# Causal attention: the diagonal blocks of the turned probabilities masked by a select on GpSimd, values half a round later

## The edit

The mask matmuls on ST are left out. GpSimd instead sets the entries of `pT` in which the key lies behind the query to zero, after the exponential, by one `affine_select` a round, in the 16 rounds of 24 whose unit lies on the diagonal (`CUTS`: rounds 0 to 7 and 16 to 23). `values` waits for them and moves from the first round of the next unit to its second. What stands between the rounds is placed anew: turns, output turns, projections and input turns mostly one round earlier, the work on `part` six rounds later, and GpSimd's normalisation is spread over the rounds, its gain one step later, the norm's variance on VectorE too.

```diff
-        TURN_AT = {1: "q1", 3: "k1", 5: "m1", 11: "m0", 20: "q0", 22: "k0"}
-        OUT1_AT, OUT0_AT = 7, 12
+        TURN_AT = {0: "q1", 2: "k1", 4: "m1", 10: "m0", 20: "q0", 22: "k0"}
+        OUT1_AT, OUT0_AT = 6, 13
+        CUTS = [v for v in range(PR) if units[v // 2][1] >= units[v // 2][0] * CH]
-        PROJ_AT = (13, 15, 17, 19)
-        XT_AT = (5, 7, 9, 11)
-        FT_AT = (0, 3, 8, 11)
-        FO_AT = (2, 5, 10, 13)
-        PARTS_AT = 10
+        PROJ_AT = (12, 14, 16, 18)
+        XT_AT = (5, 6, 8, 10)
+        FT_AT = (0, 4, 8, 10)
+        FO_AT = (2, 6, 9, 11)
+        PARTS_AT = 16
...
+            zero = pool.to_reg(0.0)
+
+            def cut(n, v):
+                r, p = v // 2, v % 2
+                q0 = units[r][2]
+                wait_alone(pool, exp_ok, n * PR + v + 3, spare)
+                rows = pT[:, r % NP, 2 * p:2 * p + 2, q0:q0 + P]
+                pool.affine_select(rows, rows, [[0, 2], [1, P]], ALU.is_ge, zero, base=0,
+                                   channel_multiplier=-1).then_inc(cut_ok, 1)
...
             with pool.Fori(0, B) as b:
                 for g in range(GROUPS):
                     n = b * GROUPS + g
-                    if g == 0:
-                        finish_bias(b)
-                    norm(n + 1)
-                    if g == 2:
-                        finish_root(b)
-                        finish_scale(b)
-                    squares(n + 2)
-                    gain(n + 2)
+                    for v in range(PR):
+                        if v in CUTS:
+                            cut(n, v)
+                        if v == 3:
+                            gain(n + 1)
+                        if v == 7:
+                            norm(n + 1)
+                        if g == 0 and v == 5:
+                            finish_bias(b)
+                        if g == 2 and v == 15:
+                            finish_root(b)
+                        if g == 2 and v == 17:
+                            finish_mean(b)
+                        if g == 2 and v == 21:
+                            finish_scale(b)
+                        if v == 23:
+                            squares(n + 2)
...
                     mm = pe.matmul(ST[:, h, q0:BANK], kT[slot][a:a + STACK, p, kt * P:(kt + 1) * P],
-                                   qmT[a:a + STACK, p, c * BANK + q0:(c + 1) * BANK], start=True, stop=not diagonal)
-                if diagonal:
-                    mm = mask_pair(ST, 1, q0)
+                                   qmT[a:a + STACK, p, c * BANK + q0:(c + 1) * BANK], start=True, stop=True)
                 mm.then_inc(st_done, 1)
...
                 pe.wait_ge(exp_ok, n * PR + 2 * r + 4)
+                pe.wait_ge(cut_ok, n * len(CUTS) + 1 + sum(v < 2 * r + 2 for v in CUTS))
...
-                        if p == 0:
+                        if p == 1:
                             values(n, r - 1, (g - 1 - (r == 0)) % GROUPS)
...
                 if p == 0:
                     act.wait_ge(pv_done, n * R + r + 1)
+                    if v in CUTS:
+                        act.wait_ge(cut_ok, n * len(CUTS) + 1 + sum(u < v - 2 for u in CUTS))
...
-                        if v == 0:
+                        if v == 1:
                             out_taken(n, 1)
-                        if v == 2 * first_of[1]:
+                        if v == 2 * first_of[1] + 1:
                             out_taken(n, 0)
...
-                        if v in (PARTS_AT + 1, PARTS_AT + 3):
-                            parts_lo(n + 1, (g + 1) % 2, (v - PARTS_AT) // 2)
-                        if v == PR - 2:
-                            norm_squares(n + 2, 0)
-                        if v == PR - 1:
-                            norm_squares(n + 2, 1)
-                            norm_variance(n + 2)
+                        if v in (PARTS_AT + 1, PARTS_AT + 2):
+                            parts_lo(n + 1, (g + 1) % 2, v - PARTS_AT - 1)
+                        if v == 3:
+                            norm_squares(n + 1, 0)
+                        if v == 4:
+                            norm_squares(n + 1, 1)
+                            norm_variance(n + 1)
```

More of the change, by code:

```diff
@@ L143, in causal_attention @@
         both_ok, mh_ok, ml_ok = sem("both_ok"), sem("mh_ok"), sem("ml_ok")
-        st_done, exp_ok, pv_done = sem("st_done"), sem("exp_ok"), sem("pv_done")
+        st_done, exp_ok, cut_ok, pv_done = sem("st_done"), sem("exp_ok"), sem("cut_ok"), sem("pv_done")
         ot_ok, inv_ok, o_ok = sem("ot_ok"), sem("inv_ok"), sem("o_ok")
@@ L262, in finish_root, with finish_mean, finish_scale @@
                 pool.tensor_tensor(rstd[:, 1, :], rstd[:, 0, :], half[:, 0:TILES], ALU.pow).then_inc(yr_ok, 1)
-            def finish_scale(b):
+            def finish_mean(b):
                 pool.tensor_tensor(xr[:, :, :], xr[:, :, :], mv[:, :, 0].unsqueeze(2).broadcast_to([P, TILES, E]),
                                    ALU.subtract).then_inc(ym_ok, 1)
+            def finish_scale(b):
                 pool.wait_ge(ym_ok, b + 1)
@@ L270, in finish_scale @@
                                    ALU.mult).then_inc(y_ok, 1)
+            zero = pool.to_reg(0.0)
[6 more added lines that the diff above has]
+                                   channel_multiplier=-1).then_inc(cut_ok, 1)
+            pool.nop().then_inc(cut_ok, 1)
             squares(0)
@@ L275, in _ @@
             squares(1)
-            gain(1)
             with pool.Fori(0, B) as b:
@@ L279, in _ @@
                     n = b * GROUPS + g
-                    if g == 0:
-                        finish_bias(b)
-                    norm(n + 1)
-                    if g == 2:
-                        finish_root(b)
-                        finish_scale(b)
-                    squares(n + 2)
-                    gain(n + 2)
+                    for v in range(PR):
[15 more added lines that the diff above has]
+                            squares(n + 2)
+            for v in CUTS:
+                cut(B * GROUPS, v)
             finish_bias(B)
@@ L357, in scores_t @@
                 pe.wait_ge(exp_ok, n * PR + v + 2)
-                diagonal = kt >= c * CH
                 for h in range(2):
@@ L726, in _ @@
                 x_lo(0, m, Z[m])
[L727 to L737, removed]
+            for s in range(2):
+                norm_squares(0, s)
+            norm_variance(0)
+            for s in range(2):
+                parts_lo(0, 0, s)
+            take(0, qT, 0)
+            take(1, kT[0], 0)
             with dve.Fori(0, B) as b:
```

## The program it belongs to

```python
q = (x @ Wq.T).reshape(N, L, H, D).transpose(0, 2, 1, 3)      # k, v alike; H = 16, D = 16
q = _layernorm(q, gq, bq); k = _layernorm(k, gk, bk)
scores = jnp.einsum('nhld,nhmd->nhlm', q, k)
causal = jnp.tril(jnp.ones((L, L), dtype=bool))
scores = jnp.where(causal, scores, -1e30)
attn = jax.nn.softmax(scores, axis=-1)
out = jnp.einsum('nhlm,nhmd->nhld', attn, v)
return out.transpose(0, 2, 1, 3).reshape(N, L, EMB) @ Wo.T + bo
x = _layernorm(x + attention(x))
```

## Baseline

| | before |
|---|---|
| median of 3 (lowest to highest) | 5509.97 us (5504.06 to 5513.26) |
| the profiled execution's own time | 5514.73 us |
| its span in the trace | 5513.1 us |
| busy share of the span: TensorE, VectorE, ScalarE, GpSimd | 87%, 68%, 54%, 41% |
| stretch 600 to 1600 us: TensorE matmuls, VectorE, ScalarE, GpSimd busy | 869, 626, 525, 411 us |
| granted TensorE clock in that stretch | 0.91 |

### Its profile

One profiled execution on the slowest core, in us unless ns is written; L12 is line 12 of the kernel. 1 busy time (PEld: TensorE's weight loads), 2 busy tenths in 40 slices (PEclk: granted clock), 3 DMA queues, 4 the chain that ended last, 5 costly groups with the idle time before them and its releaser, 6 DMA issues.

```text
span 5513.1 us, 102444 instructions
## 1 busy us (share of the span) xinstructions
PE 4783.2 (87%) x35500; PEld 3765.1 (68%) x35500; DVE 3751.1 (68%) x7027; ACT 3000.5 (54%) x6311; POOL 2285.6 (41%) x1480
## 2 busy tenths in 40 slices
PE   5888888888888769999999989969999999998992
PEld 4555555555555358888888878858888888887882
DVE  4666656666666368888888855557888888884557
ACT  3555555555555346676666643326666766663330
POOL 5334344434343134444444434434444444443442
PEclk8998999999989779999999989989999999999996
DMA  1000000000000010000000011120000000001116
GB/s 59 24 2 24 24 2 24 6 20 24 2 25 16 8 58 18 18 17 17 17 17 17 17 35 50 48 69 17 17 17 17 17 19 17 17 15 45 53 48 211
DMA packets 153124, 160.42 MB, mean 29 GB/s; under 512 B 10268, under 2 KB 143415, under 8 KB 152759
## 3 DMA queue, kind: packets, MB, share of 16 engines
q1 hardware_dynamic: 147990, 139.45, 8.0%
q10 hardware_dynamic: 4896, 17.83, 1.0%
HBM read 102.42 MB, written 54.82 MB: 29 GB/s over the span
## 4 chain that ended last, share of the span: by engine, by line
PE 41%; DVE 11%; issue 7%; ACT 4%; DMA 1%; DVEq 1%; POOL 0%; ACTq 0%; SPq 0%; POOLq 0%
PE l_F L1204 12%; PE l_F L1333 5%; PE l_T L1333 5%; PE l_O L1259 4%; PE l_T L1243 3%; DVE l_mx L1591 3%; DVE l_qd L1569 3%; PE l_S L1344 2%; PE l_F L1222 2%; PE l_S L1233 2%; ACT l_prob L1398 2%; DVE l_pT_lo L1599 2%; ACT l_pT_hi L1406 1%; PE l_F L1344 1%; PE l_O L1344 1%
## 5 line engine op out<-in xcount | busy, mean ns | idle before, releaser
L666 DVE TENSOR_REDUCE a_pm<-a_S 128x2 f32<-128x1024 f32 (+3 forms) x768 | 735.5, 958 | 473.1 <-PE a_S L337 326.6
L546 ACT ACTIVATE a_pT<-a_ST 128x1024 f32<-128x1024 f32 (+3 forms) x792 | 642.7, 811 | 639.1 <-PE a_ST L337 419.1
L1398 ACT ACTIVATE l_prob<-l_S,l_mx,l_rn 128x256 f32<-128x256 f32 x1024 | 567.0, 567 | 187.9 <-DVE l_mx L1594 187.9
L1122 POOL TENSOR_TENSOR l_ta<-l_kc,l_tab 128x512 f32<-128x512 f32 x130 | 168.1, 1293 | 1108.4 <-ACT l_kc L1379 1108.4
L348 PE MATMUL a_S<-a_kT,a_qT 48*128 48x512 f32 (+3 forms) x1536 | 354.3, 457 | 216.6 <-DVE a_pm L666 194.0
L348 PEld LDWEIGHTS a_S<-a_kT,a_qT 48*128 48x128 f32 x1536 | 152.7, 194 | 514.4 <-DVE a_pm L666 366.6
L1259 PE MATMUL l_O<-l_v,l_pT_hi 128*128 128x128 f32 x2048 | 476.7, 294 | 21.4 <-DVE l_pT_lo L1599 15.6
L1243 PE MATMUL l_T<-l_ident,l_prob 128*128 128x128 f32 x2048 | 331.1, 300 | 171.7 <-ACT l_prob L1398 171.7
L1599 DVE TENSOR_TENSOR l_pT_lo<-l_T,l_pT_hi 128x512 fp32r<-128x512 f32 x512 | 342.1, 689 | 173.9 <-ACT l_pT_hi L1406 168.1
L227 POOL TENSOR_TENSOR a_qk_sq<-a_qk 128x1024 f32<-128x1024 f32 x34 | 64.4, 1895 | 951.6 <-ACT a_vals L526 951.6
L1158 POOL TENSOR_TENSOR m_hid_lo<-m_hid,m_hid_hi 128x512 fp32r<-128x512 f32 x192 | 250.0, 1302 | 498.2 <-ACT m_hid_hi L1480 498.0
(11 more groups left out here) (267 smaller groups left out, 14471.6 us busy)
## 6 DMA issues: line engine op xcount, KB each, us to landing
m_x<-states SPq DMA_DIRECT2D x34, 512.0 KB, 4.0
l_xt<-states SPq DMA_DIRECT2D x130, 128.0 KB, 2.1
states<-l_yb SPq DMA_DIRECT2D x130, 128.0 KB, 1.7
states<-m_y SPq DMA_DIRECT2D x32, 512.0 KB, 2.9
a_xr<-x SPq DMA_DIRECT2D x9, 1024.0 KB, 5.6
a_xb<-x SPq DMA_DIRECT2D x9, 1024.0 KB, 7.6
states<-a_xr SPq DMA_DIRECT2D x9, 1024.0 KB, 4.4
f_y<-states ACTq DMA_DIRECT2D x18, 512.0 KB, 4.7
```

The costliest lines, as they stand in the source:

```text
L546: act.activation(pT[:, r % NP, 2 * p:2 * p + 2, q0:BANK], ST[:, :, q0:BANK], ACT.Exp).then_inc(exp_ok, 1)
L666: dve.tensor_reduce(pm[:, 2 * p:2 * p + 2, at:at + 1], S[:, :, 0:k1 - k0], AX.X, ALU.max, negate=True).then_inc(max_ok, 1)
L1398: e = act.activation(prob[:, hh].rearrange("p a n -> p (a n)"), S[:, hh % HH, :], ACT.Exp, bias=mx[:, 1, hh:hh + 1], scale=rn[:, v, hh:hh ...
```

## On the chip

Run time went down by 1.8%.

| | before | after |
|---|---|---|
| median (lowest to highest) | 5509.36 us (5504.06 to 5513.26) | 5408.8 us (5406.53 to 5414.7) |
| ratio after to before, 95% interval | | 0.982 (0.9803 to 0.9837) |
| profiled span | 5513.1 us | 5408.8 us |
| TensorE matmuls | 35500 | 33388 |
| busy share: TensorE, VectorE, ScalarE, GpSimd | 87%, 68%, 54%, 41% | 87%, 70%, 55%, 46% |

What follows compares the result with a forecast made beforehand. TensorE's queue was taken to bound the kernel. Mask matmuls (1.7 us a step) and moved values (1.0) give 2.7 us, 86 us over 32 steps; less 4 us for selects, 5428 us, 8 times in 10 between 5375 and 5480.

Steps and rivals of the forecast that it cites:

- What bounds the stretch: TensorE's queue: 600 to 1600 us: steps of 55.4 us bound by TensorE's queue, which stands idle before score matmuls for only 124 us.
- The mask matmuls give back 1.7 us a step, 54 us: Diagonal rounds: four mask matmuls hold the queue 0.21 us, 3.4 us a step; eight rounds' worth, 1.7 us, comes back.
- four light ones: Diagonal rounds outside the last two units with little else on TensorE, bound by score, maximum, next score; no gain counted.
- the last four: Rounds of the last two units, left out of the 8 x 0.21 us and counted as heavy and light pairs.
- Moving values off the turns gives 1.0 us a step, 32 us: Last two units: values move to the light round, a pair takes about 3.8 us instead of 4.30, 1.0 us for both.
- The spread of the work on queries and keys: GpSimd's long power of 10.6 us falls into the eight rounds without a select; no gain of its own counted.
- The selects cost 4 us: GpSimd, 16 selects a step at 0.4 to 0.8 us, 6 to 13 us a step; few late, 4 us taken off.
- the feared 2.5 us: A select at 2.5 us makes GpSimd set the pace, some 240 us more, 5750 us; chance of slower 0.08.

## Review

### Why the range held and the sum did not

The main cause of the 101 us is where the work stands, not that masks became selects. With all the new places but the mask matmuls still on TensorE and no selects, the kernel took 5411.1 us, beside 5408.8 us for the whole change. Replacing 64 mask matmuls a step by 16 selects added nothing to that. The rounds below are the 24 parts of a step, each counted from the start of its row maximum on VectorE to the start of the next, and summed over all 32 steps. The parts of the gain, one after another:

| step | us | difference |
|---|---|---|
| before | 5506 to 5508 | |
| the work on queries and keys spread over other rounds | 5452.8 | -53 |
| values half a round later, turns and projections moved | 5411.1 | -42 |
| mask matmuls left out, nothing in their place | 5373.1 | -38 |
| selects put in (the change) | 5408.8 | +36 |

Point by point:

- **What bounds the stretch: TensorE's queue.** Held in part. The rounds that mattered most were those in which TensorE has little work and waits for VectorE's maximum, and the ones behind them, which ran at a lower clock.
- **The mask matmuls give back 1.7 us a step, 54 us.** Direction right, size too large. The sum counts eight rounds at 0.21 us: the 16 on the diagonal less four light ones and less the last four (its wording takes both from twelve, its eight is right for 16). Measured were 38 us in the new order, and 11 us (ratio 0.9977) when the mask matmuls alone were left out of the kernel before. The diagonal rounds themselves, the only ones that had them, became 27 us shorter in the old order and 15 us in the new. Nearly all the rest of both numbers comes from rounds 8 to 15, where no mask matmul stood: 19 us longer in the old order, 25 us shorter in the new. In the old order the granted clock in 100 to 1600 us fell from 0.91 to 0.88, some 90 us more at 1.2 GHz; in the new order it was 0.93 to 0.95 with the mask matmuls and 0.93 to 0.94 without, so the fall isn't a fixed price of leaving them out. At 1.2 GHz a pair of score matmuls 512 wide takes 0.79 us, at the high level 0.50 us. The sum had no term for the clock, nor for rounds off the diagonal. The Trainium skill, TensorE: Matmul & The Clock Gate, Part 1, says that the throttled state is the default and that activity lifts it; the trace agrees, as in the old order fewer matmuls on the same path came with a lower clock.
- **Moving values off the turns gives 1.0 us a step, 32 us.** Right. A heavy and a light round together went from 4.30 to 3.87 us, 3.8 forecast. With the mask matmuls kept, moving values, turns and projections was worth 42 us; the last four rounds of a step, for which the 32 us were forecast, account for 30 of them.
- **The spread of the work on queries and keys was priced at nothing. This is the step that failed.** The sum took it only as the thing that keeps GpSimd's long power away from the selects. Alone, with masks and TensorE's order as before, it gave 53 us, the largest part of the result. The two sums of squares of 0.68 us and the variance of 0.20 us stood on VectorE between the maxima of rounds 22, 23 and 0, where TensorE had little else to do and waited 1.2 to 1.5 us. With them moved, rounds 22 and 23 became 25 us shorter over the loop, and rounds 0 to 2, whose mean clock rose from 0.71 to 0.89, 28 us shorter. Over 100 to 1600 us the clock was 0.93 to 0.94, where it was 0.91.
- **The selects cost 4 us.** The price of one was right (0.4 to 0.8 us forecast, 0.41 measured; the feared 2.5 us did not come) and the values waited for selects only 2.8 us in 1000, but they cost 36 us. In one step of four, VectorE's subtraction with both inputs in SBUF fell under GpSimd's 3.61 us block of the layer norm and took 3.80 us in place of 0.69. All such subtractions took 70.8 us in the whole trace, 45.7 us without selects. The rest lies mostly in the four rounds behind, partly at the low clock: in 848 to 853 us, behind one such stop, it was 0.66. With the selects kept and only GpSimd's blocks moved to other rounds the kernel took 5371.0 us, as fast as without selects. The Trainium skill, SBUF — State Buffer, section "Who interferes with whom", says that a VectorE instruction with two SBUF inputs contends with a GpSimd instruction that reads SBUF; the trace agrees. The page speaks of a lock for the whole instruction, which fits too: the subtraction, 0.69 us long by itself, ended 0.55 us after GpSimd's block (843.92 + 3.61 = 847.53, 844.28 + 3.80 = 848.08).
- **What GpSimd's blocks already cost before the change.** The sum had no term for this. In the kernel before, GpSimd's two 3.6 us instructions of the layer norm stretched a cast on VectorE from 0.17 to as much as 1.74 us and a subtraction from 0.18 to 2.65 us, in one step of four; all such casts and subtractions took 46.5 us, in the changed kernel 23.5 us. Part of what the new places give, about 23 us of VectorE's time, is that this collision is gone; what it is worth in the kernel's time was not measured alone.
- **The total.** 5428 us forecast, 5409 measured: 54 + 32 - 4 = 82 us stood for 53 + 42 + 38 - 36 = 97 (101 against the 5509 us that the kernel before took beside the change). That the range held was partly luck: a missing gain of 53 us and an unseen loss of 32 us partly cancelled.

How the 53 us split between the shorter chain and the kept clock was not run apart, nor VectorE's sums of squares apart from GpSimd's work, which moved with them; that the gain lies in the rounds from which the sums were taken, and in those right behind, speaks for the sums. Nor was it tried what makes up the other 12 of the 42 us. Between these two kernels rounds 8 to 11 became 17 us shorter, and eight VectorE subtractions that had taken 1.63 us under a GpSimd product were back at 0.18 us.

### What to carry to other kernels

When a change removes work from one engine and re-places other work to make room, price every move: small operations on the engine whose result the light rounds wait for can be worth more than the work that is removed. Matmuls that are taken out beside waits may be paid back in part by a lower clock, so read the granted clock of the stretch before and after. An operation put on GpSimd must be judged by what it does to that queue's other blocks: look for VectorE instructions that these now overlap, those with two SBUF inputs first (here a cast with one was stretched too), and look in the kernel before as well.

### What was not expected of the hardware

- Leaving out a seventh of the matmuls in a stretch where TensorE was busy 87% of the time came with a granted clock of 0.88, where it had been 0.91; in the new order, leaving out the same matmuls hardly changed it.
- A wait of TensorE for one or two maxima (1.45 us idle, then light rounds) was followed by a clock at one half for the next rounds: two score matmuls 128 wide took 0.47 us there and 0.33 us at the high level. With 1.25 us idle in the same place of another kernel the clock stayed high.
- A 0.69 us subtraction on VectorE took 3.80 to 4.01 us in the steps in which it started under a 3.61 us instruction of GpSimd, and the two selects behind the block then took 1.22 us together, where two take 0.8. In the kernel before, a subtraction of 16 elements a partition, 0.18 us by itself, took 2.65 us under such an instruction.
